# Reordering what stands between the level products of a gated scan, loading the input by groups, and taking one root first in the opening

**Trace summary.** How to read it: one execution, slowest core, us unless ns; L and a number is a source line. 1 busy time by engine, 2 the same in 40 slices (tenths; PEclk the granted TensorE clock), 3 DMA queues, 4 the chain that set the end, 5 groups by cost and what they waited for, 6 DMA issues and landing times. The chain is left out here.

```text
span 1303.7 us, 50178 instructions
## 1 busy us (share of the span) xinstructions
PE 1253.9 (96%) x21288; PEld 999.1 (77%) x21288; DVE 987.9 (76%) x2139; ACT 829.0 (64%) x1533; POOL 873.1 (67%) x948
## 2 busy tenths in 40 slices
PE   5999999999999999999999979999999999999998
PEld 3777787787777788778877867777777777777776
DVE  4789798887888988988888867687666666666665
ACT  5466767667766665766766644666666666666664
POOL 5466577568558657756855875677777776777775
PEclk9899999999999999999999969999999999999999
DMA  8000000000000000000000000000000000000000
GB/s 233 31 4 4 4 4 4 3 4 4 4 4 4 4 4 4 4 3 4 4 3 4 3 3 1 1 9 9 9 9 17 9 9 9 9 9 9 10 9 17
DMA packets 18126, 15.86 MB, mean 12 GB/s; under 512 B 2816, under 2 KB 15472, under 8 KB 17904
## 3 DMA queue, kind: packets, MB, share of 16 engines
q1 hardware_dynamic: 17904, 12.65, 3.4%
HBM read 8.45 MB, written 4.19 MB: 10 GB/s over the span
## 5 line engine op out<-in xcount | busy, mean ns | idle before, releaser
L1441 POOL TENSOR_TENSOR HGL<-HG,HGH 128x512 fp32r<-128x512 f32 x222 | 288.1, 1302 | 148.7 <-ACT HGH L1374 147.2
L1042 DVE TENSOR_TENSOR Z<-Z,TT 128x512 f32<-128x512 f32 x384 | 263.8, 727 | 34.6 <-PE L L760 24.5
L1478 DVE TENSOR_TENSOR TU<-SG,U 128x512 f32<-128x512 f32 x176 | 120.1, 682 | 128.0 <-PE U L329 69.2
L1418 ACT ACTIVATE SG<-G 128x512 f32<-128x512 f32 x224 | 133.3, 595 | 112.1 <-PE G L329 111.9
L1374 ACT ACTIVATE HGH<-HG 128x512 fp32r<-128x512 f32 x224 | 140.6, 627 | 36.8 <-DVE HG L1482 32.5
L1482 DVE TENSOR_TENSOR HG<-TU,C 128x512 f32<-128x512 f32 x176 | 120.9, 687 | 6.1
L757 PEld LDWEIGHTS L<-Z 64*64 64x64 f32 x6144 | 103.0, 138 | 25.9 <-DVE Z L1042 19.4
L841 ACT ACTIVATE Z<-PJ 128x512 f32<-128x512 f32 x64 | 38.4, 601 | 128.1 <-PE PJ L329 128.1
L757 PE MATMUL L<-Z 64*64 64x32 f32 x6144 | 114.0, 223 | 5.0 <-DVE Z L1042 3.7
L967 POOL TENSOR_TENSOR Z<-Z,AL 128x512 f32<-128x512 f32 x64 | 87.4, 1376 | 43.4 <-ACT Z L851 24.1
L1067 DVE COPY_PREDICATED AC<-MASK,L 128x512 f32<-128x512 uint32 x128 | 109.7, 857 | 0.0
(11 more groups left out here) (204 smaller groups left out, 3134.2 us busy)
## 6 DMA issues: line engine op xcount, KB each, us to landing
out<-X SPq DMA_DIRECT2D x15, 256.0 KB, 2.3
GUR<-in_L_ffn_w_gate SPq DMA_DIRECT2D x1, 704.0 KB, 16.7
GUR<-in_L_ffn_w_up SPq DMA_DIRECT2D x1, 704.0 KB, 7.0
WD<-in_L_ffn_w_down SPq DMA_DIRECT2D x1, 704.0 KB, 4.6
X<-in_L_attn_x SPq DMA_DIRECT2D x2, 256.0 KB, 3.6
Z<-in_L_attn_Wk SPq DMA_DIRECT2D x1, 256.0 KB, 3.1
Z<-in_L_attn_Wa SPq DMA_DIRECT2D x1, 256.0 KB, 4.1
Z<-in_L_attn_Wq SPq DMA_DIRECT2D x1, 256.0 KB, 4.3
```

Source lines behind the costliest of these rows:

```text
L1042: nc.vector.tensor_tensor(z, z, run, ALU.mult).then_inc(s.up, 1)
L1418: nc.scalar.activation(SG[0:rows, n % 2, :], G[n % 2][0:rows, :], ACT.Silu).then_inc(s.silu_done, 1)
L1441: nc.gpsimd.tensor_tensor(HGL[0:rows, n % RING, :], HG[0:rows, n % RING, :], HGH[0:rows, n % RING, :].bitcast(F32), ALU.subtract).then_inc ...
L1478: nc.vector.tensor_tensor(TU[:, n % 2, :], SG[:, n % 2, :], U[n % 2][:, :], ALU.mult).then_inc(s.tu_done, 1)
```

**Timings so far.**

| what | value |
|---|---|
| median of 3 runs | 1300.12 us (1299.5 to 1301.6) |
| the profiled execution's own time | 1305.49 us |
| its span | 1303.7 us |
| TensorE busy, 60 to 770 us of the span (attention) | 690.70 of 710.00 us |
| VectorE, ScalarE, GpSimd busy there | 604.01, 470.50, 477.69 us |
| granted clock of TensorE there | 0.99 |
| from one level 0 of the first half to the next, one group | 535.20 to 581.51 us |
| start of a projection to the start of one right behind it | 579.60 to 580.40 us |
| first projection of the opening on TensorE | 13.94 us |

**Task.**

```python
xn = (x - mu) / jnp.sqrt(var + LN_EPS) * gamma + beta      # x is already layer-normed once
q, k, v = heads(xn @ Wq), heads(xn @ Wk), heads(xn @ Wv)   # 8 heads of 64
alpha = jax.nn.sigmoid(heads(xn @ Wa + ba))
k = k / jnp.maximum(knorm, NORM_EPS)
def step(S, inp):
    q_t, k_t, v_t, a_t = inp
    S = a_t[..., None] * S + k_t[..., None] * v_t[..., None, :]
    return (S, jnp.einsum('bhji,bhj->bhi', S, q_t))
...
x = x + _layernorm(_L0_attn_ref(_layernorm(x)))
x = x + _layernorm(_L0_ffn_ref(_layernorm(x)))
```

**Modification.** The items are reordered at three places of `BESIDE`; the order in which ScalarE and the banks take them follows. The one load of groups 2 to 15 becomes fourteen, each held until two more level products are done, and the load of the expert weights waits for level products too. In the opening GpSimd takes the root for the doubly normed input alone first, VectorE subtracts the mean meanwhile, ScalarE only scales, and each tile is transposed when it is ready. The plain norm of group 0 moves from ahead of the first level to level 2.

```diff
--- before.py
+++ after.py
@@ BESIDE: what TensorE does behind each level, (half c, level l) @@
-                      (0, 2): [("k", 0, 3), ("s", 0, 2), ("q", 0, 2)],
-                      (0, 3): [("q", 0, 3), ("s", 0, 3)],
+                      (0, 2): [("s", 0, 2), ("k", 0, 3)],
+                      (0, 3): [("q", 0, 2), ("q", 0, 3), ("s", 0, 3)],
...
-                      (1, 2): [("k", 1, 0), ("l", -2, 0), ("a", 1, 0)],
+                      (1, 2): [("l", -2, 0), ("k", 1, 0), ("a", 1, 0)],
...
-                      (1, 5): [("q", 1, 1), ("s", 1, 1), ("a", 1, 1)],
-                      (1, 6): [("a", 1, 2), ("a", 1, 3)]}
+                      (1, 5): [("q", 1, 1), ("s", 1, 1)],
+                      (1, 6): [("a", 1, 1), ("a", 1, 2), ("a", 1, 3)]}
@@ opening_loads @@
-                sp.dma_start(X[:, 2 * NT:, :].rearrange("p (g t) d -> p g t d", t=NT), x_g[:, 2:, :, :]).then_inc(load_rest, 16)
+                for g in range(2, NG):
+                    sp.wait_ge(s.lv_done, 2 * g)
+                    sp.dma_start(X[:, g * NT:(g + 1) * NT, :], x_g[:, g, :, :]).then_inc(load_x[g - 2], 16)
+                sp.wait_ge(s.lv_done, 2 * (NL + 9))
@@ opening_pool @@
-                roots(pool, link, COMING, first.in_stat, 1, first.in_root)
+                pool.wait_ge(first.in_stat, 1)
+                mean, var = MVA[:, COMING, :, 0], MVA[:, COMING, :, 1]
+                nc.gpsimd.tensor_scalar(VAR[:, 1, :], var, 1 + LN_EPS, LN_EPS * LN_EPS, ALU.mult, ALU.add).then_inc(first.root_step, 1)
+                nc.gpsimd.tensor_scalar(VAR[:, 0, :], var, LN_EPS, None, ALU.add).then_inc(first.root_step, 1)
+                pool.wait_ge(first.root_step, 1)
+                nc.gpsimd.tensor_tensor(RSA[:, TWICE, :], VAR[:, 1, :], HALF[:, 0:NT], ALU.pow).then_inc(first.in_root, 1)
+                pool.wait_ge(first.root_step, 2)
+                nc.gpsimd.tensor_tensor(RSA[:, PLAIN[COMING], :], VAR[:, 0, :], HALF[:, 0:NT], ALU.pow).then_inc(first.root_step, 1)
+                nc.gpsimd.tensor_scalar(NBA[:, PLAIN[COMING], :], mean, -1.0, None, ALU.mult).then_inc(first.root_step, 1)
+                pool.wait_ge(first.root_step, 4)
+                nc.gpsimd.tensor_tensor(NBA[:, PLAIN[COMING], :], NBA[:, PLAIN[COMING], :], RSA[:, PLAIN[COMING], :], ALU.mult).then_inc(first.in_root, 1)
@@ opening_act @@
+                act.wait_ge(first.centred, 1)
                 act.wait_ge(first.in_root, 1)
-                apply(TWICE, lambda t: group_tile(0, t), lambda t: XHAT[:, t, :]).then_inc(first.xhat_ready, 1)
+                for t in range(NT):
+                    nc.scalar.activation(XHAT[:, t, :], XH2[:, t, :], ACT.Copy, scale=RSA[:, TWICE, t:t + 1]).then_inc(first.xhat_ready, 1)
@@ opening_tensor @@
-                pe.wait_ge(first.xhat_ready, 1)
                 for t in range(NT):
+                    pe.wait_ge(first.xhat_ready, t + 1)
                     last = nc.tensor.transpose(OB[1][:, t * P:(t + 1) * P], XHAT[:, t, :], ident[:, :])
@@ opening_vector @@
                 statistics(link, COMING, lambda t: group_tile(0, t), first.in_stat)
+                v.wait_ge(first.in_stat, 1)
+                for t in range(NT):
+                    last = nc.vector.tensor_scalar(XH2[:, t, :], group_tile(0, t), MVA[:, COMING, t, 0:1], None, ALU.subtract)
+                last.then_inc(first.centred, 1)
...
                 v.wait_ge(load_next, 16)
+                v.wait_ge(first.in_root, 2)
                 statistics(link, COMING, tile_of(1), s.in_stat)
@@ scalar engine @@
-                    apply(PLAIN[COMING], tile_of(0), lambda t: X1[:, 0, t, :]).then_inc(s.x1_ready, 1)
                     act.wait_ge(first.cleared, 2)
+                    act.wait_ge(first.in_root, 2)
                     for g, c, l in STEPS:
...
+                        if (g, c, l) == (0, 0, 2):
+                            apply(PLAIN[COMING], tile_of(0), lambda t: X1[:, 0, t, :]).then_inc(s.x1_ready, 1)
                         for it in plan[g, c, l]:
-                            if (c, l) == (1, BLOCKS) and it[0] == "a":
+                            if (c, l) == (1, BLOCKS) and it[0] == "s":
                                 spread(g, c)
                             take(it)
@@ vector engine, (c, l) == (1, 6) @@
-                            if g == 0:
-                                v.wait_ge(load_rest, 16)
+                            if g < NG - 2:
+                                v.wait_ge(load_x[g], 16)
```

More of the change, by code:

```diff
@@ L125, in __init__ @@
         self.in_root = sem("in_root")
+        self.root_step = sem("root_step")
+        self.centred = sem("centred")
         self.w_high = sem("w_high")
@@ L308, in build @@
         XL = sbuf(top, "XL", [P, 2, GT], F32R)
-        load_first, load_rest, load_ffn, stored = sem("load_first"), sem("load_rest"), sem("load_ffn"), sem("stored")
+        load_first, load_ffn, stored = sem("load_first"), sem("load_ffn"), sem("stored")
         load_c, load_sel = sem("load_c"), sem("load_sel")
@@ L565, in build @@
             load_ident, load_gb, load_small, load_mask, load_next = sem("load_ident"), sem("load_gb"), sem("load_small"), sem("load_mask"), sem("load_next")
+            load_x = [sem(f"load_x{g}") for g in range(2, NG)]
             load_weight = [sem(f"load_weight{i}") for i in range(4)]
```

**Effect.** Run time went up by 2.5%.

The changed kernel takes 1332.06 us (median of 4 runs, 1329.79 to 1334.44) against 1299.81 us before (4 runs, 1298.22 to 1301.6). The ratio is 1.0248 with a 95% interval of 1.0224 to 1.0272: slower by 32 us.

What follows compares the result with a forecast made beforehand. It took TensorE as busy nearly always, with VectorE and ScalarE close behind and in places releasing its next step. 1300 plus 18 (1.3 us in some 14 groups) minus 2 for the opening gave 1316, taken as 1315 us; range 1299 to 1322.

Steps and rivals of the forecast that it cites:

- Both causes that it named: First half: the q item put behind level 3, which comes no earlier; second half: a1's activation put behind ScalarE's 1.17 us placement.
- 8.4 us for the second halves: End of the second half: next level 0 about 0.6 us later per group, over some 14 groups.
- 10.5 us for the first halves: Between levels 3 and 4 of the first half: about 0.75 us lost per group, over some 14 groups.
- the term of 0.75 us per group: First half: one more projection, 0.8 us, between levels 3 and 4, while level 3 comes no earlier; loss about 0.75 us.
- some 14 groups: Attention: number of groups taken to lose 1.3 us each over both halves, together 18 us.
- VectorE's unpaused work up to the level-2 update: First half: VectorE works without pause to the level-2 update, just after which level 3 starts; TensorE would wait there instead.
- the credit of 0.28 us for the logits ahead of k: Second half: array changes spared by 64-column items beside level products save 0.28 us per group, taken off the delay.
- the delay of 0.85 us: End of second half: with a1 behind the placement, then a3 and the array change, next level 0 starts about 0.85 us later.
- about 2 us were given back in the sum: Opening: ScalarE's wait of 1.16 us and most of 0.8 us of transposes saved, about 2 us.

**Why the prediction was wrong in its size and right in its direction.**

**The direction held.** The forecast was slower, 1315 us in a range of 1299 to 1322. It came to 1332.06 us, slower by 32 us and outside the range. Both causes that it named are the ones that the runs show. The new opening and the loads by groups are not among them: with all item lists put back and the rest of the change kept, the kernel took 1298.96 us against 1299.55 us. What failed are sizes in the sum: 8.4 us for the second halves, where putting their lists back gave 17.7, and 10.5 us for the first halves, where it gave 16.2.

**The main cause is two items that were moved across a step which another engine releases.** The first is the projection q, moved from behind level 2 to behind level 3. Level 3 waits for VectorE's update of level 2 and did not come earlier by it, so TensorE waits about 0.8 us ahead of it and has one projection more behind it. With the q item moved alone and every other list as before, the kernel took 1316.39 us against 1300.61. The second is the gate projection a1, moved from behind level 5 to behind level 6. Its activation on ScalarE thereby falls behind a placement of 1.17 us, and a3, the next but one in the same bank, waits 1.2 to 1.5 us for it. With ScalarE alone changed to take a1 first, the changed kernel took 1312.70 instead of 1332.06 us, though TensorE's order stayed as it was.

**First half: the term of 0.75 us per group had no part for the clock.** It was reckoned as one projection of 0.8 us more between level 3 and level 4. The halves grew by 0.5 to 1.0 us in ten of sixteen, and by 0.3 to 0.4 us in the first two. In the other four they grew by 1.6 to 2.3 us, because the granted clock fell to 0.50 behind the new wait: about 1.2 us more in each. The prediction had no such term. That 0.75 us comes near the ten is in part luck. In group 14, level 3 comes no earlier, as was said (3.62 us behind level 2 in both kernels), but from level 3 to level 4 there are 3.72 instead of 2.52 us, 1.2 us more, and 0.6 us of it comes back behind level 4 (3.30 instead of 3.87 us). And about 0.15 us of the growth is not the moved projection's: a first half grows by that much when only the second half's lists are changed. The prediction also counted some 14 groups where all 16 first halves and 15 second ones are longer. Measured, this half costs 16.2 us (its lists put back alone: 1315.82 us) where 0.75 times 14 makes 10.5 us.

**What releases level 3 was only half seen.** The prediction read VectorE's unpaused work up to the level-2 update as what sets the release of level 3. With 1.2 us of that work, norm statistics, left out, the kernel took 1329.09 us, no clear gain: VectorE then waited 0.60 us for the kv products of TensorE, and what level 3 gained was mostly lost behind it, where item s waited for ScalarE's read of the moved projection. With that wait and the state updates behind it left out, the wait ahead of level 3 went in the groups concerned, their first halves took 24.2 us instead of 25.0 or 26.2, and the kernel took 1321.14 us. So the release goes from TensorE's kv over states, merge and update back to TensorE, beside VectorE's own backlog. In the changed kernel the two end close together: the kv products end at 560.67 us and VectorE takes them up at 561.01.

The Trainium skill (TensorE: Matmul & The Clock Gate, section "Step-by-step: what each phase is for") says that matmuls stay in program order and that only weight loads are pulled ahead. The trace agrees: at the end of the second half the placement that the next group's level 0 has to follow ends at 551.88 us, but level 0 stands behind a3, which waits until 552.64 for its bank, and starts at 553.55.

**Second half: the steps that failed are the credit of 0.28 us for the logits ahead of k, and the delay of 0.85 us, which is 1.0.** The prediction took a half to be 0.6 us longer, the delay of level 0 less the credit. The spared array change is real, since from level 2 to level 3 there are 3.22 us (586.45 to 589.67) instead of 3.60 (565.94 to 569.54). But from level 0 to the projection q1 there are 16.74 and 16.75 us in that same half of the two traces, and 17.03 and 17.03 us in the one before it, where q1 waits 0.22 us for VectorE in both. The gain is lost before it reaches the engine that sets the end, ScalarE. The kernel that keeps the logits ahead of k but has a1 back in its place takes 22.31 to 22.33 us for the second halves of groups 2, 4 and 6, where before takes 22.30 or 22.31 and the changed kernel 23.32. So the credit is nothing, and the whole 1.0 us is a1's. Over 15 halves that makes 14.4 us in the trace, and about 0.15 us in each next first half comes on top. By the run with this half's lists put back alone (1314.36 us) it is 17.7 us, where the sum had 0.6 times 14, 8.4 us.

**Opening: about 2 us were given back in the sum, and no run shows them.** The first projection does start 1.57 us earlier (12.37 instead of 13.94 us), and the first level 0 is 1.08 us earlier. With all item lists as before, the new opening and the loads together gave 0.6 us by the medians; the interval of the ratio, 0.9979 to 1.0002, reaches from a gain of 2.7 us to a loss of 0.3 us. So the term is neither shown nor refuted. It is too small to explain the miss either way.

**What to carry to other kernels.**

Before an item is moved across a step on a busy engine, find what releases that step: if it is another engine, work ahead of it is free filling and work behind it is paid in full, and a spared array change of 0.1 us can't make up for 0.8 us. An item's place in one engine's list also sets its place in the order of the engine that reads it out; check what that engine then does first. Where the release is found on another engine, follow it one step further back before naming the cause, since it can come from the first engine itself.

**What the runs showed of the hardware.**

The granted clock of TensorE can fall behind a wait of less than 1 us. Stretches of the changed kernel around the level 3 at 564.35 us (busy time of PE, PEld, DVE, ACT and POOL with instructions, granted clock, DMA share, GB/s):

```profile
560.00:562.00 2.00, 2.00 (x100) 1.89 (x96) 2.00 (x8) 0.36 (x2) 1.77 (x4) 1.00 0.00 0
562.00:564.00 2.00, 1.26 (x15) 0.70 (x11) 2.00 (x5) 0.39 (x1) 1.85 (x3) 1.00 0.03 8
564.00:566.00 2.00, 1.65 (x65) 1.59 (x65) 2.00 (x5) 1.85 (x5) 1.83 (x3) 0.67 0.00 0
566.00:568.00 2.00, 2.00 (x9) 1.61 (x6) 1.42 (x3) 0.97 (x3) 1.02 (x3) 0.50 0.02 4
568.00:570.00 2.00, 2.00 (x82) 1.62 (x81) 0.35 (x2) 1.63 (x5) 0.55 (x1) 0.98 0.04 12
```

The clock goes from full (2.4 GHz) to half (1.2 GHz) after TensorE had waited 0.31 us (until 562.61) and 0.77 us (until 564.35), and is back at 0.98 in the stretch from 568 us. Such a half takes 26.1 to 26.3 us where its neighbours take 24.9 to 25.1: 1.2 us for a wait of 0.8. It happened in 4 of the 15 first halves behind that of group 0, though the waits were alike in the others. It goes with the wait ahead of level 3: of the kernels whose level 3 waits 0.7 to 0.9 us in nearly every group, each had such halves (4 in the changed kernel, 7 with a1 back in its place, 3 with ScalarE taking a1 first, and 5 with q moved alone, where k doesn't wait). None had one among the kernels without that wait (before, all lists back, the first half's lists back, the state updates left out). The longer wait of 1.4 us at the end of the second half was followed by no drop in the changed kernel, but by one in the kernel without the norm statistics (clock 0.50 from 1 us behind level 0 on, a first half of 26.2 us). The two levels are those that the Trainium skill gives (TensorE: Matmul & The Clock Gate, section "What's actually happening"): half rate when idle, full rate when busy.

A change between items that use the array differently costs about 0.1 us. A projection that follows another starts 0.80 us after it (579.60 to 580.40 before), and an item s starts 0.89 us after a projection (543.39 to 544.28). The Trainium skill (TensorEngine Tiling (Array Packing), section "Key Properties") says that changing the tiling mode drains TensorE, which agrees in kind.
